# Feed-forward stage of a graph network: adding gather, a shifted copy of x1 from the edge products, shared norm instructions

## The edit

In the edge products of the second layer, the sync engine also reads x1 in 80 tiles, GpSimd adds `ln2_b` to each, two after the gathers of each edge tile from the fifth on and the last eight behind the loop, and the result goes to a new DRAM array `xb_d`. In the feed-forward, the gather adds its rows in place to the loaded tile of x1 and leaves out rows past 5119; the sum on VectorE and the addition of `ln2_b` on GpSimd are gone, and `xb` is loaded instead, 10 steps behind x. The ring of x is 16 tiles. The three norms of a step share one root, one reciprocal and one shift instruction; statistics stay one per norm. Stores are 21 steps behind loads, the loops are unrolled by 16 in place of 8.

```diff
+        if shifted:
+            nodes, shift = f.sb("nodes", [P, 4, D]), f.sb("shift", [P, D])
+            shift_loaded, shift_done = f.sem("shift_loaded"), f.sem("shift_done")
+            nodes_in, nodes_out = ([f.sem(f"nodes_{n}{b}") for b in range(4)] for n in ("in", "out"))
...
+            if shifted:
+                sp.dma_start(shift[:], shifted[0].partition_broadcast(P)).then_inc(shift_loaded, 16)
+                def copy(t):
+                    if t.exists(NT):
+                        b = t.slot(4)
+                        if t.reuses(4):
+                            sp.wait_ge(nodes_out[b], 16 * t.turn(4))
+                        sp.dma_start(nodes[:, b, :], rows(table, t.m)).then_inc(nodes_in[b], 16)
+                    t = t.back(2)
+                    if t.exists(NT):
+                        b = t.slot(4)
+                        sp.wait_ge(shift_done, t.m + 1)
+                        sp.dma_start(rows(shifted[1], t.m), nodes[:, b, :]).then_inc(nodes_out[b], 16)
+                tiles(sp, NT, 2, copy)
+                for b in range(4):
+                    sp.wait_ge(nodes_out[b], 16 * (NT // 4))
...
+            LATE = 4
+            def shift_nodes(pair):
+                if pair == 0:
+                    pool.wait_ge(shift_loaded, 16)
+                for m in (2 * pair, 2 * pair + 1):
+                    pool.wait_ge(nodes_in[m % 4], 16 * (m // 4 + 1))
+                    nc.gpsimd.tensor_tensor(nodes[:, m % 4, :], nodes[:, m % 4, :], shift[:], ALU.add).then_inc(shift_done, 1)
...
                 gather(nc, t, order.key_idx, table, xk[:, r, :], g_key[r])
+                if shifted and t.m >= LATE:
+                    shift_nodes(t.m - LATE)
...
             unrolled(ET, 0, step)
+            if shifted:
+                for pair in range(ET - LATE, ET):
+                    shift_nodes(pair)
...
+class StepNorms:
+    def __init__(self, nc, f, s, count, ring):
+        self.nc, self.f, self.ring, self.eps = nc, f, ring, s.eps
+        self.st, self.mv = f.sb("norm_st", [P, ring, count, 6]), f.sb("norm_mv", [P, ring, count, 2])
+        self.dev, self.rs, self.shifts = (f.sb(f"norm_{n}", [P, ring, count]) for n in ("dev", "rs", "shifts"))
+        self.chunked = [f.sem(f"norm_chunked{n}") for n in range(count)]
+        self.averaged = [f.sem(f"norm_averaged{n}") for n in range(count)]
+        self.rooted, self.inverted, self.shifted = f.sem("norm_rooted"), f.sem("norm_inverted"), f.sem("norm_shifted")
+    def chunk(self, step, n, x):
+        self.nc.vector.bn_stats(self.st[:, step.slot(self.ring), n, :], x).then_inc(self.chunked[n], 1)
+    def moments(self, dve, step, n, t):
+        r = step.slot(self.ring)
+        dve.wait_ge(self.chunked[n], t.m + 1)
+        dve.sem_inc(self.f.passed_dve, 1)
+        self.nc.vector.bn_aggr(self.mv[:, r, n, :], self.st[:, r, n, :]).then_inc(self.averaged[n], 1)
+    def root(self, act, step, parts):
+        r = step.slot(self.ring)
+        for n, t in parts:
+            act.wait_ge(self.averaged[n], t.m + 1)
+        self.nc.scalar.activation(self.dev[:, r, :], self.mv[:, r, :, 1], ACT.Sqrt, bias=self.eps).then_inc(self.rooted, 1)
+    def invert(self, dve, step):
+        r = step.slot(self.ring)
+        dve.wait_ge(self.rooted, step.m + 1)
+        self.nc.vector.reciprocal(self.rs[:, r, :], self.dev[:, r, :]).then_inc(self.inverted, 1)
+    def shift(self, dve, step):
+        r = step.slot(self.ring)
+        dve.wait_ge(self.inverted, step.m + 1)
+        self.nc.vector.scalar_tensor_tensor(self.shifts[:, r, :], self.mv[:, r, :, 0], -1.0, self.rs[:, r, :],
+                                            ALU.mult, ALU.mult).then_inc(self.shifted, 1)
+    def apply(self, step, n, out, x):
+        r = step.slot(self.ring)
+        return self.nc.scalar.activation(out, x, ACT.Identity, bias=self.shifts[:, r, n:n + 1], scale=self.rs[:, r, n:n + 1])
...
-        U, F1 = 8, DFF + 1
-        x, g, y, z1 = (f.sb(n, [P, r, D]) for n, r in (("x", 8), ("g", 4), ("y", 4), ("z1", 2)))
+        U, F1 = 16, DFF + 1
+        x, z1 = (f.sb(n, [P, r, D]) for n, r in (("x", 16), ("z1", 2)))
...
-        n1, n2, n3 = (Norm(nc, f, s, n, 4) for n in ("n1", "n2", "n3"))
+        norms = StepNorms(nc, f, s, 3, 4)
...
             def step(t):
                 if t.exists(NT):
-                    r = t.slot(8)
-                    if t.reuses(8):
-                        sp.wait_ge(xb_done, t.m - 7)
+                    r = t.slot(16)
+                    if t.reuses(16):
+                        sp.wait_ge(z1_done, t.m - 15)
                     sp.dma_start(x[:, r, :], rows(s.x1, t.m)).then_inc(loaded[r], 16)
-                t = t.back(17)
+                t6 = t.back(10)
+                if t6.exists(NT):
+                    r = t6.slot(8)
+                    if t6.reuses(8):
+                        sp.wait_ge(y3_done, t6.m - 7)
+                    sp.dma_start(xb[:, r, :], rows(s.xb, t6.m)).then_inc(xb_loaded[r], 16)
+                t = t.back(21)
                 if t.exists(NT):
                     sp.wait_ge(z3_done, t.m + 1)
                     sp.dma_start(rows(s.x2, t.m), z3[:, t.slot(2), :]).then_inc(stored[t.slot(2)], 16)
-            tiles(sp, NT, 17, step, U, 3)
+            tiles(sp, NT, 21, step, U, 2)
             for b in range(2):
                 sp.wait_ge(stored[b], 16 * (NT // 2))
         @f.block.gpsimd
         def _(pool):
-            pool.wait_ge(params, 144)
-            def step(t):
-                t7, t13 = t.back(7), t.back(13)
-                if t.exists(NT):
-                    r = t.slot(4)
-                    if t.reuses(4):
-                        pool.wait_ge(y_done, t.m - 3)
-                        pool.wait_ge(gathered[r], 16 * t.turn(4))
-                    gather(nc, t, order.place, s.edge_out, g[:, r, :], gathered[r])
+            pool.wait_ge(params, 128)
+            def step(t):
+                t13 = t.back(13)
                 if t13.exists(NT):
                     b = t13.slot(2)
                     pool.wait_ge(z2_done, t13.m + 1)
                     if t13.reuses(2):
                         pool.wait_ge(y3_done, t13.m - 1)
                     nc.gpsimd.tensor_tensor(gained[:, b, :], z2[:, b, :], g2[:], ALU.mult).then_inc(gain_done, 1)
-                if t7.exists(NT):
-                    pool.wait_ge(loaded[t7.slot(8)], 16 * t7.turn(8) + 16)
-                    if t7.reuses(8):
-                        pool.wait_ge(y3_done, t7.m - 7)
-                    nc.gpsimd.tensor_tensor(xb[:, t7.slot(8), :], x[:, t7.slot(8), :], b2n[:], ALU.add).then_inc(xb_done, 1)
+                if t.exists(NT):
+                    r = t.slot(16)
+                    pool.wait_ge(loaded[r], 16 * t.turn(16) + 16)
+                    if t.reuses(16):
+                        pool.wait_ge(gathered[r], 16 * t.turn(16))
+                    nc.gpsimd.indirect_dma_start(out=x[:, r, :], out_offset=None, in_=s.edge_out,
+                                                 in_offset=bass.IndirectOffsetOnAxis(ap=order.place[:, t.m:t.m + 1], axis=0),
+                                                 bounds_check=SLOTS - 1, oob_is_err=False, compute_op=ALU.add).then_inc(gathered[r], 16)
             unrolled(NT, 13, step, U)
         @f.block.vector
         def _(dve):
-            dve.wait_ge(params, 144)
+            nc.vector.memset(norms.mv[:], 1.0).then_inc(blanked, 1)
+            dve.wait_ge(params, 128)
+            dve.wait_ge(blanked, 1)
             nc.vector.tensor_tensor(w2[DFF:F1, :], shifts[DFF:F1, 0, :], shifts[DFF:F1, 1, :], ALU.add).then_inc(set_up, 1)
             nc.vector.memset(hid[DFF:F1, :, :], 1.0).then_inc(set_up, 1)
             for k in range(KC):
             nc.vector.tensor_tensor(bias1[:], b1[:], ps_h[0][0:DFF, 0:1], ALU.add).then_inc(set_up, 1)
             def step(t):
-                t2, t8, t10, t12, t14 = (t.back(k) for k in (2, 8, 10, 12, 14))
+                before, t8, t12 = t.back(2), t.back(8), t.back(12)
                 if t8.exists(NT):
                     dve.wait_ge(f_done, t8.m + 1)
-                    n2.chunk(dve, t8, ps_f[t8.slot(4)][:])
+                    norms.chunk(t, 1, ps_f[t8.slot(4)][:])
                 if t.exists(NT):
-                    r = t.slot(4)
-                    dve.wait_ge(loaded[t.slot(8)], 16 * t.turn(8) + 16)
-                    dve.wait_ge(gathered[r], 16 * t.turn(4) + 16)
-                    if t.reuses(4):
-                        dve.wait_ge(z1_done, t.m - 3)
-                    nc.vector.tensor_tensor(y[:, r, :], x[:, t.slot(8), :], g[:, r, :], ALU.add).then_inc(y_done, 1)
+                    r = t.slot(16)
+                    dve.wait_ge(gathered[r], 16 * t.turn(16) + 16)
+                    norms.chunk(t, 0, x[:, r, :])
                 if t8.exists(NT):
-                    n2.moments(dve, t8)
+                    norms.moments(dve, t, 1, t8)
+                if before.exists(NT + 12):
+                    norms.invert(dve, before)
```

(70 more changed lines are left out.)

## The computation

```python
o = a @ Wo
x = _layernorm(h + o, ln1_g, ln1_b)
f = jax.nn.relu(x @ W1 + b1) @ W2 + b2
return _layernorm(x + f, ln2_g, ln2_b)
...
x = _layernorm(x + _L1_gnn_ref(x, src, dst, ...), axis=-1)
```

## The kernel as it stood

| | us |
|---|---|
| time, median of 3 | 2876.3 |
| profiled execution, its own time | 2875.5 |
| its span in the trace | 2873.7 |
| `qkv1`, first to last gather issued | 697.7 to 1038.1 |
| `ffn`, first load to last store issued | 1283.6 to 1712.4 |

### One profiled run, no edit

One profiled execution on the slowest core, in us unless ns is written; L12 is line 12 of the kernel. 1 busy time (PEld: TensorE's weight loads), 2 busy tenths in 40 slices (PEclk: granted clock), 3 DMA queues, 4 the chain that ended last, 5 costly groups with the idle time before them and its releaser, 6 DMA issues. The chain is left out here.

```text
span 2873.7 us, 42177 instructions
## 1 busy us (share of the span) xinstructions
PE 2314.4 (81%) x10820; PEld 1718.9 (60%) x10820; DVE 1857.3 (65%) x4864; ACT 1135.0 (39%) x2425; POOL 1221.9 (43%) x1032
## 2 busy tenths in 40 slices
PE   3319959997999996978888858996766669999775
PEld 3207748885888874756566638982422258888432
DVE  7837858996222225549999974556799942222577
ACT  0003328896222222326666662330077742222123
POOL 1754516764222210008877754530199922222136
PEclk9659979998999997989888878998899979999876
DMA  1133446775222212125444433321599941122225
GB/s 46 39 115 105 123 139 197 244 245 189 59 59 58 58 31 85 62 102 164 158 147 147 149 109 114 108 73 45 210 337 362 361 151 57 57 58 58 75 90 175
DMA packets 173826, 370.96 MB, mean 129 GB/s; under 512 B 37632, under 2 KB 39394, under 8 KB 172980
## 3 DMA queue, kind: packets, MB, share of 16 engines
q1 hardware_dynamic: 123188, 212.53, 21.3%
q0 software_dynamic: 50560, 157.58, 18.3%
HBM read 242.58 MB, written 127.52 MB: 129 GB/s over the span
## 5 line engine op out<-in xcount | busy, mean ns | idle before, releaser
L584 POOL DMA_INDIRECT qkv_xo<-x_d,other_idx x80 | 75.6, 945 | 533.5 <-PE qkv_ps_tk L573 505.5
L1329 DVE TENSOR_TENSOR qkv_prod<-qkv_ps_k,qkv_q 128x512 f32<-128x512 f32 x80 | 55.3, 692 | 314.2 <-PE qkv_ps_k L566 314.2
L584 POOL DMA_INDIRECT ffn_g<-edge_out_d,place x80 | 96.2, 1203 | 269.2 <-DMA ffn_b2n<-in_ln_b 248.8
L1369 ACT ACTIVATE values<-qkv_ps_v 128x512 f32 (+1 forms) x80 | 47.8, 597 | 392.9 <-PE qkv_ps_v L566 392.9
L584 POOL DMA_INDIRECT res_g<-edge_out_d,place x80 | 111.4, 1393 | 167.0 <-DMA res_shift<-in_gat_b 151.3
L1318 DVE TENSOR_TENSOR qkv_x_o_lo<-qkv_ps_to,qkv_x_o_hi 128x512 fp32r<-128x512 f32 x80 | 55.3, 691 | 178.1 <-ACT qkv_x_o_hi L1357 178.1
L1557 PE MATMUL res_ps_y<-res_x,packed 128*128 128x512 f32 x160 | 90.3, 646 | 84.5 <-DMA res_g<-edge_out_d,place 48.7
L1877 PE MATMUL ffn_ps_f<-ffn_w,ffn_hid 65*128 65x512 f32 x160 | 95.7, 682 | 60.7 <-ACT ffn_hid L1841 59.0
L398 POOL DMA_INDIRECT table_d<-pay,slot x80 | 113.9, 1424 | 66.2 <-issue 66.2
L1614 POOL TENSOR_TENSOR sage_y<-sage_x,sage_half 128x512 f32<-128x512 f32 x80 | 103.7, 1296 | 84.6 <-ACT sage_z L638 66.8
L883 ACT ACTIVATE agg_hi<-agg_ps_t 128x512 fp32r<-128x512 f32 x80 | 47.9, 598 | 225.0 <-PE agg_ps_t L573 225.0
(11 more groups left out here) (337 smaller groups left out, 7607.1 us busy)
## 6 DMA issues: line engine op xcount, KB each, us to landing
edge_out_d<-agg_o SPq DMA_DIRECT2D x80, 256.0 KB, 2.0
sage_x<-in_x SPq DMA_DIRECT2D x80, 256.0 KB, 3.1
x_d<-sage_z SPq DMA_DIRECT2D x80, 256.0 KB, 2.7
ffn_x<-x_d SPq DMA_DIRECT2D x80, 256.0 KB, 2.6
x_d<-ffn_z SPq DMA_DIRECT2D x80, 256.0 KB, 2.0
res_x<-x_d SPq DMA_DIRECT2D x80, 256.0 KB, 5.0
x_d<-res_z SPq DMA_DIRECT2D x80, 256.0 KB, 4.1
out<-res_z SPq DMA_DIRECT2D x80, 256.0 KB
```

What stands on the lines that cost most here:

```text
L584: nc.gpsimd.indirect_dma_start(out=out, out_offset=None, in_=table, in_offset=bass.IndirectOffsetOnAxis(ap=idx[:, t.m:t.m + 1], axis=0)).t ...
L1329: nc.vector.tensor_tensor(prod[:, b, :], ps_k[:], q[:, b, :], ALU.mult).then_inc(k_read, 1)
```

## Measured

Run time went down by 4.0%.

The kernel takes 2760.3 us (median of 4 runs, 2756.4 to 2763.0) against 2876.4 before (median of 4, 2876.3 to 2877.0); the ratio is 0.9595, with a 95% interval of 0.9578 to 0.9612. The profiled execution is the slowest of the four and has a span of 2761.2 us.

The account below looks back on a forecast made before the run. The prediction took VectorE to bound the feed-forward stage before and TensorE after, at 4.15 us a tile: about 65 steady tiles saving 1.02 us each, 66 us, less 5 of costs, a gain of 61, so 2815 us, range 2790 to 2842.

Parts of the forecast that it names:

- VectorE as the limit before: Feed-forward stage: VectorE, busy for 293.6 of 300 us, sets the pace at 5.06 us of a tile's 5.17.
- The two engines holding each other up: Feed-forward: without GpSimd's addition of `b2n`, VectorE's 1.55 us sum of `gained` and `xb` gets 0.6 us shorter.
- VectorE at about 3.0 us a tile, ScalarE at 3.0, GpSimd at 2.5: Feed-forward: forecast engine times a tile after the change, with sums, small norm instructions and GpSimd's addition taken off.
- The limit moves to TensorE: Feed-forward: with the other engines relieved, TensorE, which the change leaves as it is, becomes the limit.
- TensorE at 4.15 us a tile: Feed-forward: TensorE's 4.28 us at clock 0.86 becomes 4.15; about 65 steady tiles save 1.02 us each, 66 us.
- The comparison with the edge products: TensorE, closer to always busy, should get a better clock, as in the edge products: 0.98 at 255 of 261 us.
- The costs: First feed-forward tile waits for load, then gather, 3 us; x1 copy's end sticks out of edge products, 1 to 3.
- The way to end slower: Feed-forward: each tile waits for a late adding gather, 5.4 us a tile, about 2896 us; chance of any slowdown 0.03.

## Review

### Why the prediction was wrong

The main cause of the outcome: VectorE, busy for 294 of 300 us of the feed-forward stage, lost about 1.9 of its 5.0 us a tile, and the next limit, TensorE, turned out to stand at 3.36 us a tile and not at the 4.15 that was forecast. A tile went from 5.15 to 3.36 us, and the stage from 428.8 to 308.6. The larger part of it, by the kernel before itself, is that VectorE's and GpSimd's instructions no longer hold each other up: its first eight steady tiles, in which they happened not to meet, took 3.95 us each, and the later ones 5.3.

- VectorE as the limit before: right. With only the shifted copy of x1 added and GpSimd's addition of `ln2_b` gone, VectorE's busy time fell by 0.84 us a tile and the tile by 0.84.
- The two engines holding each other up, taken as 0.6 us: right in kind and too small. In that same run VectorE's sum of `gained` and `xb` went from 1.55 to 0.65 us, and the kernel took 2825.3 us, 52 faster, nearly half of the gain. The stage was otherwise as before, but for the load of `xb` in the addition's place and slots of x that come free sooner.
- VectorE at about 3.0 us a tile, ScalarE at 3.0, GpSimd at 2.5: 3.13, 3.12 and 2.84 were measured. The adding gather costs GpSimd 0.3 us more to issue than the plain one. That VectorE came out close hides two misses: the sum with `xb` lost 0.86 us and not 0.6, and fewer small norm instructions are worth 0.20 us of busy time and not 0.47, as their records overlap.
- The limit moves to TensorE: right. It was busy for 200 of 200 us, its matmuls behind the wait for ScalarE all took 591 to 596 ns (up to 697 where it does wait), and taking nine tenths of the `xb` loads away, a DMA share of 0.71 in place of 0.94, left the time at 2758.9 us.
- TensorE at 4.15 us a tile: this step failed, and by it the sum. It took the busy time of an engine that was not at its limit, 4.28 us a tile at a granted clock of 0.86, as the work to be done, and allowed only 0.13 for a better clock. Scaled by the clock alone it is 4.28 x 0.86 = 3.68 us. The runs that kept TensorE waiting at a clock of 1.00 show 3.61: the one with the shifted copy alone, and the one with VectorE given two more statistics a tile and TensorE's work untouched, in its first 130 us. The remaining 0.26, down to 3.35, is what a break adds to busy time: the first of the two matmuls with `hid` (the ReLU's output) behind it takes 0.70 us in place of 0.59, and the 0.16 us by which the pair otherwise overlaps the transposes before it are gone. With 3.36 in the sum, 65 tiles times (5.17 - 3.36) are 118 us, less 5 are 113, against the measured 116.
- The trace of the kernel before had most of this: from 1340 to 1372 us, at a clock of 1.00, TensorE is busy for 29.1 of 32 us at 3.95 us a tile, about 3.6 a tile. The 300 us window averaged it away.
- The comparison with the edge products (a clock of 0.98 with TensorE busy for 0.98 of the time) was made, and then only 0.13 us were taken for it; 4.28 us at 0.86 are 3.76 at 0.98.
- The costs: 5 us forecast, and next to nothing was found. The first store comes 54.8 us into the stage before and 55.2 after, so the load ahead of the gather cost 0.4 us and not 3, and the copy of x1 made the edge products 0.6 us longer, not 1 to 3. In the profiled executions the rest of the kernel took 7.7 us more, mostly in code that did not change; kernels that share it differ by as much. That the forecast 5 lies near 7.7 is luck.
- The way to end slower, a gather that lands too late: VectorE waited for it for 1.8 us in 200. With the ring back at 8 tiles, unrolling by 8 and stores 17 steps behind, something else came: GpSimd waited 16.5 of 190 us for loads, VectorE's sum met its multiplication again (1.13 us in place of 0.69), and the kernel took 2786.3 us.

The parts do not add up. Undone alone, the shared norm instructions are worth 4.6 us, the adding gather 10.4 and the ring with the unrolling and the later stores 26, 41 together; on top of the shifted copy alone the three brought 65 (2825.3 to 2760.3). Undone one at a time they look smaller, since behind VectorE (3.13) the others stand at 2.8 to 3.4 us a tile. That the shared norms and the adding gather both bring so little alone, because either is enough to let VectorE under 3.5 us, fits their windows; a run without both was not made.

### What to carry to other kernels

When the limit is to move to another engine, cost that engine as it will be when it is the limit: busy time times granted clock, less what each wait adds to it, and not the busy time that it shows while it is kept waiting. Cut the steady stage into short windows first: a stretch at the full clock and with short waits may stand in the trace already, as the eight tiles at 3.95 us did here. An instruction on VectorE that is longer than its like of the same shape points to a GpSimd instruction beside it; look at both ends on the timeline. GpSimd's multiplication at 1.81 us in place of 1.27 only looked like one: it was recorded from before the end of its own gather's issue. Undo parts one by one only to see what is still needed, not to divide the gain: near a new limit each part looks small.

### What the runs showed of the hardware

The adding gather leaves out rows past its bound and moves only the rows that are there. The DMA view, first of the kernel before (1340 to 1640 us), then of the changed one (1345 to 1545 us):

```profile
q0 software_dynamic: 4721, 15.47, 18.6%
```

```profile
q0 software_dynamic: 8639, 6.24, 20.4%
...
ffn_x<-edge_out_d,place POOLq DMA_INDIRECT x60, 5.4
```

The columns of a queue are packets, MB and the share of 16 engines' time; the last line has the count of adding gathers and the median from issue to landing, 5.4 us. With the counts of 59 and 60 gathers that is 262 KB each before and 104 KB after. But a byte costs more: 20.4% of 16 engines for 200 us are 10.9 engine-us for one adding gather of 104 KB, 0.105 us a KB, and 18.6% for 300 us are 15.1 for a plain one of 262 KB, 0.058 us a KB. In the run with the plain gather in the changed stage, where the engines are as busy, it is 33.2% of 190 us in 54 gathers, 18.7 engine-us or 0.072 us a KB. And a DMA share of 0.94 was no limit: the changed kernel carried 266 GB/s at it, and the one with the plain gather 296.

In the kernel before, VectorE and GpSimd locked in step. One sum on VectorE that met two GpSimd instructions (3.20 us in place of 0.66) moved the engines against each other, and each of the 47 later tiles looked at collided in the same place.
